# Random-feature angles from 32 rows in plain float32 instead of 128 rows in three split products

**Profiler page.** How to read it: one execution, slowest core, us unless ns; L and a number is a source line. 1 busy time by engine, 2 the same in 40 slices (tenths; PEclk the granted TensorE clock), 3 DMA queues, 4 the chain that set the end, 5 groups by cost and what they waited for, 6 DMA issues and landing times. The chain is left out here.

```text
span 4923.9 us, 68399 instructions
## 1 busy us (share of the span) xinstructions
PE 3925.4 (80%) x23926; PEld 3253.9 (66%) x23926; DVE 2971.4 (60%) x5172; ACT 1709.8 (35%) x2346; POOL 1573.6 (32%) x962
## 2 busy tenths in 40 slices
PE   7999998289488887887896998755688888881997
PEld 3787887288467776776893555433577776771997
DVE  2666565377544544454666778788566666666553
ACT  0656653144133333333102434323233333320433
POOL 0100000343565536653103555400555454431010
PEclk9999997589788888998797999978787777775998
DMA  2000000455200000000000000000000000000000
GB/s 66 2 1 1 1 1 1 139 187 190 85 11 1 0 0 8 1 0 18 0 0 34 1 0 0 0 0 0 9 1 1 1 1 1 1 1 13 13 9 31
DMA packets 46740, 102.33 MB, mean 21 GB/s; under 512 B 12681, under 2 KB 31609, under 8 KB 40313
## 3 DMA queue, kind: packets, MB, share of 16 engines
q1 hardware_dynamic: 38542, 83.81, 5.1%
q0 software_dynamic: 7904, 13.29, 0.9%
q10 hardware_dynamic: 88, 2.52, 0.2%
HBM read 80.55 MB, written 19.01 MB: 20 GB/s over the span
## 5 line engine op out<-in xcount | busy, mean ns | idle before, releaser
L1553 POOL TENSOR_TENSOR diff_km<-diff_kt,diff_own 128x1824 fp32r<-128x1824 f32 x128 | 412.3, 3245 | 248.8 <-PE diff_ps L1633 248.7
L2373 POOL TENSOR_TENSOR gla_taken<-gla_state,gla_qt 128x456 f32<-128x456 f32 x256 | 278.9, 1101 | 280.6 <-DVE gla_state L2604 190.8
L2604 DVE TENSOR_TENSOR_SCAN gla_state<-gla_at,gla_ps 128x460 f32<-128x460 f32 x256 | 268.2, 1095 | 30.7 <-PE gla_ps L2432 8.4
L1656 PEld LDWEIGHTS diff_po<-diff_v,diff_pt 114*114 114x114 f32 x2048 | 256.0, 203 | 45.7 <-ACT diff_pt L1757 44.9
L1656 PE MATMUL diff_po<-diff_v,diff_pt 114*114 114x17 f32 x2048 | 262.9, 266 | 27.5 <-ACT diff_pt L1757 27.5
L1633 PE MATMUL diff_ps<-diff_km,diff_qt 128*114 128x456 f32 x768 | 249.6, 495 | 43.6 <-DVE diff_p L1819 32.1
L2441 PE MATMUL gla_po<-gla_taken,gla_place 128*128 128x456 f32 x512 | 243.3, 559 | 0.0
L1633 PEld LDWEIGHTS diff_ps<-diff_km,diff_qt 128*114 128x114 f32 x768 | 187.8, 253 | 81.2 <-issue 45.7
L1757 ACT ACTIVATE diff_pt<-diff_pp 114x456 f32<-114x456 f32 x256 | 133.3, 547 | 311.4 <-PE diff_pp L1644 311.3
L494 PE MATMUL rff_pa<-rff_cosines 128*114 128x114 f32 x1024 | 200.9, 280 | 26.2 <-ACT rff_cosines L572 26.2
L1553 POOL TENSOR_TENSOR gqa_km<-gqa_kt,gqa_own 128x912 fp32r<-128x912 f32 x128 | 214.6, 1713 | 10.4 <-PE gqa_ps L1633 9.7
(11 more groups left out here) (572 smaller groups left out, 9788.3 us busy)
## 6 DMA issues: line engine op xcount, KB each, us to landing
blocks_w<-in_top_w SPq DMA_DIRECT2D x44, 1024.0 KB, 6.7
top_xd<-first_zero SPq DMA_DIRECT2D x1, 5632.0 KB, 18.4
blocks_x<-top_xd SPq DMA_DIRECT2D x22, 256.0 KB, 4.2
top_yd<-blocks_y POOLq DMA_DIRECT2D x22, 256.0 KB, 4.2
xmoe_w<-in_xmoe_w SPq DMA_DIRECT2D x16, 256.0 KB, 2.8
out<-resid SPq DMA_DIRECT2D x1, 3648.0 KB
patches<-in_patches SPq DMA_DIRECT2D x8, 444.0 KB, 3.3
blocks_b<-in_top_b SPq DMA_DIRECT2D x22, 128.0 KB, 3.5
```

The costliest lines, as they stand in the source:

```text
L1553: last = pool.tensor_tensor(masked_part[:, n % 2, x:x + nh, :], src.unsqueeze(1).to_broadcast([P, nh, T]), own[:].unsqueeze(2).to_broadcas ...
L1656: last = pe.matmul(po[:T, 0, x * (DH + 1):(x + 1) * (DH + 1)], pt[:T, n % 2, x, :], v1[:T, parity, j, head, :], start=True, stop=True)
L2373: pool.tensor_tensor(taken[:, w % 4], state[:, w % 4, :, 1:], qt[:, q, w // DH], ALU.mult).then_inc(taken_ready, 1)
L2604: dve.tensor_tensor_scan(state[:, w % 4].rearrange("p j t -> p (j t)"), at[:, q, w // DH].rearrange("p j t -> p (j t)"), ps[:, w % 4, :G * ...
```

**Starting point.**

| | us |
|---|---|
| median of three runs | 4926.84 |
| the runs | 4914.59, 4926.84, 4931.02 |
| span of the profiled execution | 4923.9 |
| TensorE busy, whole span | 3925.4 (80%) |
| the attention stage, 120 to 802 us: length | 682.00 |
| in it TensorE busy | 633.30 |
| in it TensorE weight loads | 552.80 |
| in it VectorE busy | 432.46 |
| in it ScalarE busy | 415.37 |
| in it GpSimd busy | 38.94 |
| in it mean granted TensorE clock, as a share of 2.4 GHz | 0.94 |

**Reference program.**

```python
def _phi_rff(t, Wr, br):
    proj = jnp.einsum('bnhd,hdr->bnhr', t, Wr) + br
    return jnp.concatenate([jnp.cos(proj), jnp.sin(proj)], axis=-1) / math.sqrt(RFF)
...
q = (x @ Wq.T).reshape(B, N, HEADS, DK)
k = (x @ Wk.T).reshape(B, N, HEADS, DK)
v = (x @ Wv.T).reshape(B, N, HEADS, DK)
# phi(q), phi(k); attention weights phi(q) . phi(k), divided by their sum; times v; projected by Wp
```

**Patch.** The angle products read only the 32 rows (a quarter of the partitions) that hold the head, as plain float32 with one matmul each for q and k. The columns of Wq and Wk are put in another order on the host, so that a head lies in one quarter for q and in another for k, and the weights are loaded once in each order. The split of q, k and the weights is gone, with its tiles, its semaphores and the work of ScalarE and GpSimd for it.

```diff
@@ -335,6 +335,19 @@
 
 RFF = 128
 
+ROWS = 32
+
+
+def query_block(s):
+
+    return s % 4 * 2 + s // 4
+
+
+def key_block(s):
+
+    return (s % 4 * 2 + s // 4 + 4) % 8
+
+
 TAU_1 = 6.28125
 TAU_2 = float(np.float32(round((2 * math.pi - TAU_1) * 2.0 ** 22) / 2.0 ** 22))
 TAU_3 = 2 * math.pi - TAU_1 - TAU_2
@@ -355,7 +368,7 @@
     inverse_deviation(c, 1e-5, "rff")
     with ExitStack() as st:
         wq, wk, wv, wp = (c.sb(st, f"rff_w{n}", [P, KD, D]) for n in "qkvp")
-        wr = c.sb(st, "rff_wr", [P, H, RFF])
+        wrq, wrk = (c.sb(st, f"rff_wr{n}", [P, H, RFF]) for n in "qk")
         br = c.sb(st, "rff_br", [P, H])
         brs = c.sb(st, "rff_brs", [P, H])
         turns = c.sb(st, "rff_turns", [P, H])
@@ -363,10 +376,7 @@
         quarter = c.sb(st, "rff_quarter", [P, 1])
         z = c.sb(st, "rff_z", [P, G, D])
         zt = c.sb(st, "rff_zt", [P, KD, N])
-        wrs = [c.sb(st, f"rff_wr{n}", [P, H, RFF], F32R) for n in range(2)]
-
-        qk = c.sb(st, "rff_qk", [P, 2 * KD, N])
-        qt, kt = ([c.sb(st, f"rff_{x}t{n}", [P, 2, KD, N], F32R) for n in range(2)] for x in "qk")
+        qt, kt = (c.sb(st, f"rff_{x}t", [P, 2, KD, N]) for x in "qk")
         v1 = c.sb(st, "rff_v1", [P, 2, G, H, DH + 1])
         rounded = c.sb(st, "rff_rounded", [P, 2, 2, N])
         less = c.sb(st, "rff_less", [P, 4, 2, N])
@@ -383,10 +393,10 @@
         steps_bank = c.banks(st, "rff_px", 1)
         pp = c.banks(st, "rff_pp", 4)
         pa = c.banks(st, "rff_pa", 2)
-        (w_in, wr_in, cleared, fixed, high_made, qk_split, prep_s, z_ready, step_sum, step_done, angle_sum, less_ready,
+        (w_in, wr_in, cleared, fixed, prep_s, z_ready, step_sum, step_done, angle_sum, less_ready,
          size_ready, waves_ready, pair_sum, pair_ready, mix_sum, mix_ready, o_ready, link_first, link_pairs,
          link_last) = c.sems(
-            "w_in wr_in cleared fixed high_made qk_split prep z_ready step_sum step_done angle_sum less_ready "
+            "w_in wr_in cleared fixed prep z_ready step_sum step_done angle_sum less_ready "
             "size_ready waves_ready pair_sum pair_ready mix_sum mix_ready o_ready link_first link_pairs "
             "link_last", "rff")
 
@@ -409,30 +419,14 @@
                     sp.dma_start(w[:], a[name]).then_inc(w_in, 16)
                 sp.wait_ge(cleared, 1)
                 for s in range(P // DH):
-                    sp.dma_start(wr[DH * s:DH * (s + 1), s:H:P // DH, :], a["rff_wr"][:, s:H:P // DH, :])\
-                      .then_inc(wr_in, 16)
+                    for w, at in ((wrq, DH * query_block(s)), (wrk, DH * key_block(s))):
+                        sp.dma_start(w[at:at + DH, s:H:P // DH, :], a["rff_wr"][:, s:H:P // DH, :])\
+                          .then_inc(wr_in, 16)
 
             @block.gpsimd
             def _(pool):
-                pool.memset(wr[:], 0.0).then_inc(cleared, 1)
-                pool.sem_inc(qk_split, 1)
-
-                def split(g, q, x):
-
-                    n = SPLIT.index(x)
-                    high, low = (part[:, q, n % KD, :] for part in (qt if x[0] == "q" else kt))
-                    pool.wait_ge(high_made, len(SPLIT) * g + n + 1)
-                    pool.tensor_tensor(low, qk[:, n, :], whole(high), ALU.subtract).then_inc(qk_split, 1)
-
-                def group(g, q):
-                    for x in SPLIT:
-                        split(g, q, x)
-
-                group(0, 0)
-                group(1, 1)
-                with pool.Fori(0, NG // 2 - 1) as i:
-                    for u in range(2):
-                        group(2 * i + 2 + u, u)
+                pool.memset(wrq[:], 0.0)
+                pool.memset(wrk[:], 0.0).then_inc(cleared, 1)
 
             @block.tensor
             def _(pe):
@@ -477,12 +471,10 @@
                     r = H * g + h
                     if not (isinstance(g, int) and r < 2):
                         pe.wait_ge(less_ready, r - 1)
-                    if h == 0:
-                        pe.wait_ge(qk_split, len(SPLIT) * (g + 1) + 1)
-                    for s, src in enumerate((qt, kt)):
-                        for v, y in PARTS:
-                            last = pe.matmul(pp[:, 2 * (h % 2) + s, :N], wrs[v][:, h, :], src[y][:, parity, h // 8, :],
-                                             start=(v, y) == PARTS[0], stop=(v, y) == PARTS[-1])
+                    for s, (src, w, block_of) in enumerate(((qt, wrq, query_block), (kt, wrk, key_block))):
+                        at = ROWS * (block_of(h % (P // DH)) * DH // ROWS)
+                        last = pe.matmul(pp[:, 2 * (h % 2) + s, :N], w[at:at + ROWS, h, :],
+                                         src[at:at + ROWS, parity, h // (P // DH), :], start=True, stop=True)
                     last.then_inc(angle_sum, 1)
 
                 def pairs(r, h):
@@ -548,16 +540,11 @@
                         return
                     k = int(x[1])
                     act.wait_ge(step_sum, count + 1)
-                    if x not in SPLIT:
-                        act.activation((zt if x[0] == "z" else ot)[:, k, :], px[:, 0, :N], ACT.Copy)\
-                           .then_inc(step_done, 1)
-                        return
-                    m = SPLIT.index(x)
-                    act.wait_ge(qk_split, len(SPLIT) * g + 1)
-                    act.activation(qk[:, m, :], px[:, 0, :N], ACT.Copy).then_inc(step_done, 1)
-                    act.wait_ge(step_done, count + 1)
-                    act.activation((qt if x[0] == "q" else kt)[0][:, q, k, :], qk[:, m, :],
-                                   ACT.Copy).then_inc(high_made, 1)
+                    if x[0] in "zo":
+                        dst = (zt if x[0] == "z" else ot)[:, k, :]
+                    else:
+                        dst = (qt if x[0] == "q" else kt)[:, q, k, :]
+                    act.activation(dst, px[:, 0, :N], ACT.Copy).then_inc(step_done, 1)
 
                 def group(g, q, part):
                     for h in range(H):
@@ -599,10 +586,9 @@
                     prep.after(dve.scalar_tensor_tensor(br[:], turns[:], -part, br[:], ALU.mult, ALU.add))
                 prep.after(dve.tensor_scalar(br[:], br[:], 1 / (2 * math.pi), None, ALU.mult))
                 dve.tensor_scalar(brs[:], br[:], TAU_IN, None, ALU.mult)
-                dve.wait_ge(wr_in, 16 * (P // DH))
-                prep.after(dve.tensor_scalar(wr[:], wr[:], 1 / (2 * math.pi), None, ALU.mult))
-                prep.after(dve.tensor_scalar(wrs[0][:], wr[:], 1.0, None, ALU.mult))
-                dve.tensor_tensor(wrs[1][:], wr[:], whole(wrs[0][:]), ALU.subtract).then_inc(fixed, 1)
+                dve.wait_ge(wr_in, 2 * 16 * (P // DH))
+                prep.after(dve.tensor_scalar(wrq[:], wrq[:], 1 / (2 * math.pi), None, ALU.mult))
+                dve.tensor_scalar(wrk[:], wrk[:], 1 / (2 * math.pi), None, ALU.mult).then_inc(fixed, 1)
                 dve.sem_inc(pair_ready, 2)
                 dve.sem_inc(mix_ready, 1)
 
@@ -2909,6 +2895,10 @@
          "tok_cls": x["L0_tok_cls_token"][0], "tok_pos": x["L0_tok_pos_embedding"][0]}
     for n in "qkvp":
         t[f"rff_w{n}"] = matrix(x[f"L0_attn_W{n}"].T)
+    for n, block_of in (("q", query_block), ("k", key_block)):
+        heads = [P // DH * m + s for m in range(KD)
+                 for s in sorted(range(P // DH), key=block_of)]
+        t[f"rff_w{n}"] = matrix(x[f"L0_attn_W{n}"].reshape(H, DH, D)[heads].reshape(D, D).T)
     t["rff_bp"] = x["L0_attn_bp"][None]
     t["rff_br"] = x["L0_attn_br"].T
     t["rff_wr"] = x["L0_attn_Wr"].transpose(1, 0, 2)
```

**After the run.** Run time went up by 0.59%.

The changed kernel takes 4953.03 us (median of 11 runs) against 4926.84 us: a ratio of 1.0059, 95% interval 1.0044 to 1.0074, about 26 us more.

What follows compares the result with a forecast made beforehand. It took TensorE's matmuls to bound the attention stage: angle passes no shorter, 46 us added for row-shape switches, less what group-end waits swallow and freed ScalarE returns, leaving about +29 us, so 4956 us, range 4895 to 5010.

Steps and rivals of the forecast that it cites:

- The sign and the size: Whole kernel: slower by about 29 us, to 4956 us; chance of slower 0.55.
- The first term: Angle passes of a head: six removed, 1.14 us; the new ones take three slots, 1.15 us, no less than before.
- if matmuls start in order, only the second pass of q and the first of k can run side by side. Three slots make 1.15 us: Angle products of a head: q and k, two passes each, overlap in one slot only, so 1.15 us.
- The change of row shape costs about 0.18 us a switch: Around a head's angles: two switches of 0.18 us, 0.36 us more TensorE work a head, 46 us over 128.
- The sum took the clock as given: Attention stage: a head costs what its matmuls cost, 5.3 us, apart from group-end waits; no term for the clock.
- the faster case that the prediction named: Angles: q and k overlap entirely, switches nearly free, 0.37 us a head less, near 4890 us; chance of faster 0.25.
- The group ends swallow some, the freed ScalarE returns some: TensorE's waits at group ends absorb part of the 46 us and shorter ScalarE queues return some, leaving about +29 us.

**Why the prediction gave the right time by the wrong sum.**

The main cause of the loss is TensorE's granted clock. In the attention stage it fell from 0.92 to 0.82 of 2.4 GHz, and the stage grew from 716.2 to 755.2 us. What holds the clock down is that the angle products stand on 32 rows: with 64 rows instead, and the same passes, overlap and pauses, the stage took 720.8 us at a clock of 0.88 and the kernel 4932.98 us. With the old split products moved to 32 rows the clock was 0.85; with all rows in plain float32 it was 0.96, and with the old products and two added changes of row shape a head 0.92. That the rows do it is shown; by what means they do is not.

- *The sign and the size* (4956 us forecast, slower; 4953.03 us measured) came out right, but the sum behind them did not. It had the passes as long as before and added 46 us for changes of row shape, less what the group ends would swallow. The first term was wrong, and the one that counts was missing. The near hit is luck: the overlap that it left out was worth 0.38 us a head, 49 us at full clock, and the clock that it left out took about 60.
- *"if matmuls start in order, only the second pass of q and the first of k can run side by side. Three slots make 1.15 us"*: this step failed. All four weight loads are issued within 0.12 us, k's first pass starts 0.01 us behind q's, and the four passes fill two slots, about 0.77 us. The passes they replace had cost about 1.23 us, more than the 1.14 that the prediction read between their loads. With q and k put into the same quarter, so that they follow each other, the kernel took 5069.94 us; the overlap is worth 82 us of the stage.
- *The change of row shape costs about 0.18 us a switch*: right. Where q and k follow each other in one quarter, a head with four transposes takes 4.66 us; with the same four passes on all 128 rows, and so no change of row shape, 4.30 us. Two switches cost 0.36 us. Two switches with a one-column product between them, added to the old kernel, made a head 0.5 us longer and the stage 40 us. In the changed kernel the overlap pays for them: 0.77 and 0.36 us against 1.23, and at full clock such a head takes 3.90 us where it took 4.00. Where the sum overcounts is the two heads of a group with the output projection, whose one-row bias product had changed the row shape before: they gain 0.9 and 0.5 us.
- *The sum took the clock as given.* That is the missing term. By heads at full clock the change is worth about 22 us to the good, an estimate, in the direction of the faster case that the prediction named, with q and k overlapping entirely, though not its 4890 us. The measured stage is 39 us longer, so about 60 us were taken back; TensorE's two largest waits grew by under 4 us, which leaves the clock. The half clock lasts longer once it has come: at one group end 44.4 us where it was 10.2, and over the stage about 270 us where it was about 115.
- *The group ends swallow some, the freed ScalarE returns some*: neither is seen. TensorE waited 28.3 us for cosines and 23.9 us for VectorE, against 26.2 and 22.2 before.

Open: 64 rows left the clock at 0.88 and not at 0.92, though neither the type nor the switches lower it where they stand alone. Half the rows may hold it down in part, as a quarter does more; no run separates that from the type, the switches and the overlap together.

**What to carry to other kernels.**

A product cut to fewer rows saves nothing by itself: it pays when another one runs beside it, and it costs two changes of row shape. Then read the granted clock of the stage, not only the passes: here the passes and pauses came out 0.1 us a head better or more, and the clock took back more than that. Where rows are zero anyway, try the larger tile too: 64 rows with zeros cost no pass more than 32 and gave back 34 us of the stage in the profiles, 20 us of the median time.

**What the runs showed that was not expected.**

- A plain float32 product of 456 columns is recorded as two passes 0.39 us apart, and two such products in different row quarters, or halves, interleave pass by pass: 0.97 us for both together against 1.53 us on full rows.
- Filling the array with zeros raised the clock: from 0.82 on 32 rows to 0.88 on 64, with nothing else changed. On 128 rows, 112 of them zero, where the overlap and the pauses go too, angles of 1.53 us made the stage 717.3 us at a clock of 0.96; angles of 0.97 us on 32 rows made it 755.2 us at 0.82.
- A one-row product just ahead of a product on another quarter runs beside it: the heads with the output projection took 6.08 and 6.49 us where they had taken 6.99 and 6.97.
